# Storing the scaled probabilities in two-chunk pieces, and moving one block's split ahead of a wait

### Which function is being tuned?

```
q      = last_memory @ We.T                          # 256 x 512
k      = einsum('bsh,ih->bsi', all_memory, Ue)       # 256 x 200 x 512
score  = einsum('bsh,h->bs', tanh(q[:, None] + k), Ve[0])
attn   = softmax(score)
ctx    = einsum('bs,bsh->bh', attn, all_memory)
logits = concatenate([ctx, last_memory], 1) @ item_matrix_transpose   # 256 x 12500
logits = logits.at[rows, mask].set(-1e9)
out    = softmax(logits)
```

### What does the change do?

Two independent edits. The output pieces were two halves of chunk 0, then ten single chunks, then the last full chunk joined with the end of 106 items: 13 pieces. Now they are two halves of chunk 0, chunks 1 and 2, and from the fourth chunk on two chunks at a time, the last piece being the same as before: 9 pieces, with 4 KB in a run where there were 2 KB. Every third piece is ScalarE's, so it now has pieces of 256, 1024 and 1024 columns (before: 256 and three of 512), and VectorE has 256, 512, 512, 1024, 1024 and 618.

The split of block 1 is issued before the wait for the queries' copy, on ScalarE and on VectorE. The first round of VectorE's loop is written out, in the same order otherwise.

```diff
-        pieces = [slice(0, half), slice(half, WIDTH)] + [cols_of(c) for c in range(1, CHUNKS - 2)]
-        pieces.append(slice((CHUNKS - 2) * WIDTH, SIDE_ITEMS))
+        pieces = [slice(0, half), slice(half, WIDTH), cols_of(1), cols_of(2)]
+        pieces += [slice(c * WIDTH, min((c + 2) * WIDTH, SIDE_ITEMS)) for c in range(3, CHUNKS, 2)]
+        assert pieces[-1].stop == SIDE_ITEMS
...
             act.wait_ge(seconds_set, 3)
 
+            split_x(1, 0)
+            split_x(1, 1)
             act.wait_ge(q_copied, 1)
             tanh(0, 0)
             weigh_first(0)
-            split_x(1, 0)
-            split_x(1, 1)
             for m in range(1, KT):
                 tanh(0, m)
...
+            split_x(1, 0)
+            split_x(1, 1)
             dve.wait_ge(q_made, KT)
             nc.vector.tensor_copy(q_t[:], logit_ps[:, 0, 0:KT * B].rearrange("p (m b) -> p m b", m=KT)) \
                 .then_inc(q_copied, 1)
             dve.wait_ge(ve_loaded, 16)
             dve.wait_ge(seconds_set, 3)
-            for t in range(STEPS - 1):
-                if t > 0:
-                    fold_weighted(t - 1)
...
+            for m in range(1, KT):
+                weigh(0, m)
+            for t in range(1, STEPS - 1):
+                fold_weighted(t - 1)
```

More of the change, by code:

```diff
@@ L752, in _ @@
             dve.wait_ge(seconds_set, 3)
-            for t in range(STEPS - 1):
-                if t > 0:
-                    fold_weighted(t - 1)
-                    first_half = range(len(segments[t - 1]) // 2)
-                    second_half = range(len(first_half), len(segments[t - 1]))
+            for m in range(1, KT):
+                weigh(0, m)
+            for t in range(1, STEPS - 1):
+                fold_weighted(t - 1)
+                first_half = range(len(segments[t - 1]) // 2)
+                second_half = range(len(first_half), len(segments[t - 1]))
                 split_x(t + 1, 0)
-                if t > 0:
-                    split_folded(t - 1)
+                split_folded(t - 1)
                 split_x(t + 1, 1)
@@ L768, in _ @@
                 weigh(t, 1)
-                if t > 0:
-                    maximum(t - 1)
+                maximum(t - 1)
                 weigh(t, 2)
-                if t > 0:
-                    pool_memory(t - 1, first_half)
+                pool_memory(t - 1, first_half)
                 weigh(t, 3)
-                if 0 < t < STEPS - 2:
+                if t < STEPS - 2:
                     pool_memory(t - 1, second_half)
```

### What does the profiler show before the change?

How to read it: one execution, slowest core, us unless ns; L and a number is a source line. 1 busy time by engine, 2 the same in 40 slices (tenths; PEclk the granted TensorE clock), 3 DMA queues, 4 the chain that set the end, 5 groups by cost and what they waited for, 6 DMA issues and landing times.

```text
span 403.9 us, 5833 instructions; the slowest of 8 cores (398.6 to 403.9 us)
## 1 busy us (share of the span) xinstructions
PE 382.5 (95%) x1739; PEld 274.1 (68%) x1739; DVE 281.4 (70%) x1056; ACT 246.7 (61%) x692; POOL 90.5 (22%) x107
## 2 busy tenths in 40 slices
PE   5979999999999999999999999999999999999970
PEld 3968888688686888687686888686786885333330
DVE  1337788768868689868787688967898987422232
ACT  2257777767677677758667678667566675122232
POOL 4065312120322022211141131321333310100000
PEclk9698999999999999999999999999999999999995
DMA  7990384685437844485418845236525789999908
GB/s 197 351 347 32 109 257 157 209 248 202 156 124 246 273 183 173 170 311 183 159 77 313 267 163 196 99 123 234 181 74 206 275 289 315 337 341 343 322 1 317
DMA packets 18640, 86.46 MB, mean 214 GB/s; under 512 B 5648, under 2 KB 6576, under 8 KB 9392
## 3 DMA queue, kind: packets, MB, share of 16 engines
q1 hardware_dynamic: 15216, 81.19, 58.4%
q0 software_dynamic: 2384, 3.23, 2.9%
q10 hardware_dynamic: 1008, 1.66, 1.4%
HBM read 81.26 MB, written 4.81 MB: 213 GB/s over the span
## 4 chain that ended last, share of the span: by engine, by line
PE 84%; DVE 8%; ACT 3%; DMA 2%; issue 1%; ACTq 0%; DVEq 0%
PE k_ps L847 61%; PE logit_ps L891 20%; DVE x L692 3%; DMA ue_raw<-ue_l 2%; PE score_ps L874 1%; DVE weighted L676 1%; ACT k_ps L546 1%; PE logit_ps L901 1%; DVE x_lo_other L640 1%; ACT logits L624 1%; DVE neg_max L682 1%; ACT x_hi_now L496 0%; DVE weighted L652 0%; DVE x_lo_now L640 0%; ACT weighted L556 0%
## 5 line engine op out<-in xcount | busy, mean ns | idle before, releaser
L546 ACT ACTIVATE k_ps<-k_ps,q_t 128x200 f32<-128x200 f32 (+20 forms) x348 | 101.5, 353 | 38.5 <-PE k_ps L847 38.0
L450 POOL DMA_INDIRECT mask_bias<-masked_const,where x50 | 55.7, 1115 | 174.2 <-DMA mask_bias<-masked_const,where 172.4
L676 DVE SCALAR_TENSOR_TENSOR weighted<-k_ps,ve,weighted 128x512 f32<-128x512 f32 (+3 forms) x78 | 56.8, 728 | 50.5 <-ACT weighted L556 36.3
L891 PE MATMUL logit_ps<-items,cat 128*64 128x512 f32 (+1 forms) x416 | 86.5, 569 | 0.0
L847 PE MATMUL k_ps<-x_hi_other,ue_hi 128*128 128x512 f32 (+2 forms) x208 | 81.4, 391 | 4.1 <-DVE x_lo_other L645 4.1
L692 DVE CUSTOM_DVE_ANT_0 x<-x,attn 128x200 f32<-128x200 f32 (+16 forms) x336 | 85.0, 315 | 0.0
L847 PE MATMUL k_ps<-x_lo_other,ue_hi 128*128 128x512 f32 (+2 forms) x208 | 80.7, 388 | 0.0
L847 PE MATMUL k_ps<-x_hi_other,ue_lo 128*128 128x512 f32 (+2 forms) x208 | 80.7, 388 | 0.0
L847 PE MATMUL k_ps<-x_hi_now,ue_hi 128*128 128x512 f32 x192 | 76.4, 398 | 2.4 <-DVE x_lo_now L640 2.4
L847 PE MATMUL k_ps<-x_lo_now,ue_hi 128*128 128x512 f32 x192 | 75.4, 393 | 0.0
L847 PE MATMUL k_ps<-x_hi_now,ue_lo 128*128 128x512 f32 x192 | 75.4, 393 | 0.0
(11 more groups left out here) (106 smaller groups left out, 365.9 us busy)
## 6 DMA issues: line engine op xcount, KB each, us to landing
items<-items_l SPq DMA_DIRECT2D x48, 1024.0 KB, 10.9
x<-x_l SPq DMA_DIRECT2D x22, 1024.0 KB, 6.8
probs_out<-logits SPq DMA_DIRECT2D x7, 256.0 KB, 4.1
mask_bias<-logits POOLq DMA_DIRECT2D x1, 1562.5 KB, 11.9
mask_now<-mask_bias POOLq DMA_DIRECT2D x12, 128.0 KB, 4.2
we_raw<-we_l SPq DMA_DIRECT2D x1, 1024.0 KB, 11.1
x<-x_l SPq DMA_DIRECT2D x2, 512.0 KB, 12.4
items<-items_end SPq DMA_DIRECT2D x4, 212.0 KB
```

Source lines behind the costliest of these rows:

```text
L450: nc.gpsimd.indirect_dma_start(out=mask_bias, out_offset=bass.IndirectOffsetOnAxis(ap=where[:, j:j + 1], axis=0), in_=masked_const[0:B], i ...
L546: made = nc.scalar.activation(th[:, m, cols], th[:, m, cols], ACT.Tanh, bias=q_t[:, m, row:row + 1])
L676: nc.vector.scalar_tensor_tensor(w, th[:, m, cols], ve[:, m:m + 1], w, ALU.mult, ALU.add).then_inc(weighted_made, 1)
L891: made = nc.tensor.matmul(logit_ps[side * B:(side + 1) * B, bank, 0:w], cat[:, half * KT + k], items[slot][:, k, side, 0:w], start=(opens ...
```

### How fast was the old version?

| what | before |
|---|---|
| median of 3 runs | 405.15 us |
| profiled execution, its time and the span of its slowest core (core 1) | 405.71 us, 403.9 us |
| spans of the eight cores | 398.6 to 403.9 us |
| PE, DVE, ACT, POOL busy | 95%, 70%, 61%, 22% |
| PE's longest waits for another engine, from the trace | 4.1 us at the start, then 2.4 us for `x_lo_now` |
| all other waits of PE, together | 3.6 us, none over 1.0 us |
| loads of block 1 (two of 512 KB) | issued from 5.74 us on, 12.4 us to landing |
| ends of the trace | PE's last item product starts at about 389.9 us, scaling begins at 393.04 us |

### Did it help?

About level: a run takes 0.30% less time than it did.

| | before | after |
|---|---|---|
| median, 22 runs each | 405.01 us | 403.46 us |
| ratio, 95% interval | | 0.9970 (0.9958 to 0.9982) |
| profiled execution, and span of its slowest core | 405.71 us, 403.9 us (core 1) | 405.33 us, 403.5 us (core 0) |
| spans of the eight cores | 398.6 to 403.9 us | 398.5 to 403.5 us |
| mean over the eight cores: block 1's first product | 26.5 us | 25.55 us |

The kernel became faster by 0.30% (0.18 to 0.42), 1.2 us; 4.15 us had been forecast, and 403.46 lies just outside the range of 399.9 to 403.3. The profiled execution after is one of its longer ones (405.33 us against a median of 403.46), so the two profiles differ by less than the medians do. In some executions of any of these kernels the cores of one half of the chip (0 to 3, or 4 to 7) run longer; the medians here include them, the ratios and intervals leave them out.

A forecast was written before the change was run, and what follows sets the result against it. TensorE, busy 95% of the span, was taken to set the end. From 405.15 us, minus 2.3 (standstill), 1.7 (clock) and 0.3 (stores), came 400.85; predicted 401.0 us, between 399.9 and 403.3.

The forecast's parts named there:

- its two splits then fit into that idle time: Start, block 1: splits of about 1.0 us each (ScalarE) and 1.25 (VectorE) fit ScalarE's 8.7 us idle before the queries.
- 2.3 us of TensorE's standstill of 2.4 us before block 1 would go: TensorE before block 1, about 26.0 to 28.4 us: earlier splits leave only the weighing's wait, removing some 2.3 us.
- the low clock behind the standstill, 1.7 us, would go with it: TensorE from 29.8 us: clock of 0.59 over 4.2 us costs about 1.7 us, likeliest to go with the standstill.
- the queries' thin products: Rival for the clock fall near block 1: thin query products cause it, so the 1.7 us stay; no chance given.
- TensorE waits for nobody after this until the end: TensorE after block 1's gap: no later wait, so the gain of some 2.3 us should be kept.
- longer runs save 0.3 us at the stores: Output stores at the end, bound by DMA engines: longer runs save per-packet share, 0.3 us, with -0.3 to 0.8 possible.
- The feared slow drain: Stores: two-chunk pieces arrive late, last drain alone, over 3 us; with clock loss about 406.5 us; slower by over 0.3%: 0.02.

### Why was the prediction wrong?

**Outcome.** Forecast were 401.0 us and a gain of 4.15; measured were 403.46 against 405.01 us, a ratio of 0.9970 (0.9958 to 0.9982), faster by 1.2 us. The direction was right and the size was not.

**Main cause.** The splits of block 1 were put ahead of the queries' copy on VectorE. On cores whose queries are done before these splits are, five of the eight in the changed kernel's profile, the copy now waits for them, and with it tanh, the weighing and TensorE. On the slowest core of the changed kernel the queries were done at 19.5 us; the loads for the splits arrived at 19.6, the splits held VectorE until 23.0, the copy, tanh and weighing followed one after another, and TensorE stood still for 3.2 us before block 1 at 25.08, then ran nearly 6 us at half clock, which cost 2.9 us. With the whole change kept and only VectorE's copy put back before its splits, the kernel took 402.32 us, a ratio of 0.9928 (0.9892 to 0.9964). That interval and the whole change's overlap by a little. With half of GpSimd's mask scatter left out of both kernels, which takes away a second wait (below), the same edit moved the ratio from 0.9952 (0.9934 to 0.9969) to 0.9907 (0.9885 to 0.9930), and these intervals do not overlap: about 1.8 us lost to the copy's place, of the 2.9 us between forecast and measured gain.

**The step that failed: "its two splits then fit into that idle time".** The prediction let both splits of block 1 run while ScalarE waits for the queries, and took it that nothing else waits for them. The idle time of 8.7 us before the queries' arrival was read on one core, the slowest one before, whose queries ended at 23.7 us. The eight cores' queries end between 18.2 and 23.8 us, chiefly because the granted clock during the opening products differs: at full clock throughout on some cores, at half for up to 7 us on others. The loads arrive at about 19 to 21 us on nearly every core. On cores with late queries there are 3 to 4 us between the two, and the splits fit. On cores with early queries the loads come last, and what stands between them and block 1 decides: 4.0 us in the old kernel, 5.4 in the changed one, 3.5 with the copy put first. In nine profiles of the kernel and its variants 18 of 72 cores had full clock through the opening, at least one in each execution, and the time is that of the slowest of eight. The early cores used to be the fast ones (one of the old kernel started block 1 at 23.89 and had the shortest span, 398.6 us); the change made them slow ones (25.1 to 25.8) while it helped the late ones.

**That 2.3 us of TensorE's standstill of 2.4 us before block 1 would go: right on cores with late queries.** There the standstill is gone, and block 1 starts at 25.0 to 26.1 us. Over all eight cores the start moved by 0.95 us on average (26.5 to 25.55), not by 2.3.

**That the low clock behind the standstill, 1.7 us, would go with it: the mechanism was right, its share was not.** Seven of eight cores before had a half-clock stretch at block 1; where the change removed the standstill, the clock stayed at 1.00, and from block 1 to the first scaling these cores took 361.8 to 362.3 us, where the old kernel's cores with a half-clock stretch took 363.3 or more. Filling the standstill of the old kernel with ten spare products, with block 1 no earlier, also kept the clock up, on seven of eight cores, so the fall follows the standstill and not the queries' thin products. It does not follow every one: two cores with a standstill of 2.4 us, one of the old kernel and one of the kernel with the wide pieces alone, kept 1.00. The Trainium skill, page "TensorE: Matmul & The Clock Gate", section "What's actually happening", gives the engine 1.2 GHz after idling and 2.4 GHz after being busy. The traces agree with it in kind, with 0.50 granted behind most of the standstills and 1.00 where the gap was filled. In the changed kernel's profile the longer standstills of 3.2 to 4.8 us cost 2.4 to 2.9 us of clock.

**"TensorE waits for nobody after this until the end": missed.** The old kernel's slowest core already waited 0.9 us at the scores of the last full block, near 325 us; the changed kernel's slowest waited 1.5. That wait comes from mask additions on GpSimd which stretch a VectorE instruction from 0.36 to 1.32 us when they fall into a stretch where VectorE has no slack. With the first gap of the old kernel filled, two cores that had kept their clock at block 1 waited 2 us there and lost another 1.7 to the clock. With half of GpSimd's scatter left out, so that the additions come earlier, that wait vanished, and the old kernel took 403.94 us, a ratio of 0.9969. It takes part of any gain at the start, but with it gone the change still brought under 1 us.

**That longer runs save 0.3 us at the stores: seen in the DMA engines, not resolved in the time.** With the wide pieces alone the kernel took 405.20 us, 0.9996 (0.9972 to 1.0021). Packets fell from 1872 to 1296, and the stores held the engines for 8.4 to 8.6 us on all eight cores instead of 8.7 to 8.8. In the whole change's profile they held them for 8.6 to 9.2 us; two cores of the kernel with the old pieces and the early split had 9.5, so this is not the width's doing. The feared slow drain did not come either.

**Left open.** With the copy first and half of the scatter left out the kernel took 401.6 us, 2.3 to 2.5 us below the old kernel with the same half left out, where 4.15 had been forecast. That the rest is lost on cores with early queries is argued from the traces, not shown by a run: they still stand still for 2.6 to 3.2 us and lose 1.5 to 3.1 us to the clock, because the loads land at 20 to 21 us and ScalarE's two splits then run before tanh and weighing. An earlier load was not tried, nor only the first half of the split ahead. ScalarE's splits also stand behind its wait for the small weight vector `ve`, which is sent after them. On the changed kernel's slowest core the halves of block 1 landed at 18.2 and 19.5 us and `ve` at 19.6, so by these landings splits ahead of that wait would end about 1.2 us earlier (an estimate; no run has it). That the scatter's end varies by 68 us between cores and executions is seen, not explained.

### What carries over to other kernels?

Before an instruction is moved ahead of a wait in an in-order queue, read on every core when that wait ends and when the moved instruction's own inputs arrive; if the order of the two differs by core, the move trades one core's gain for another's loss, and the slowest core decides. Move only what the longer chain needs: here the 0.4 us copy on VectorE, which a whole chain waits for, belongs before 2.4 us of splits. When a wait has several conditions, look up when each was met: the trace names the last one to come, and here it named a half that the waiting product did not need. Price a removed standstill together with the low clock behind it, and a lengthened one too.

### What was not expected of the hardware?

- The cost of the half-clock stretch is not proportional to the standstill: about 1.7 us on five of the six cores of the old kernel that stood still for 2.4 us, and nothing on the sixth; 1.4 to 3.1 us behind standstills of 3.0 to 6.1 us; nothing behind ten of 0.5 to 1.6 us.
- In the opening products the low clock cost 0, 1.7 or 3.4 us, differing by core and execution of the same program; this moves the queries' end by more than the whole change was worth.
- One GpSimd addition of 128x512 cost VectorE about 1 us where it met a two-input instruction (0.36 us became 1.32). Cutting 25 of GpSimd's 50 small scatters moved the additions away from VectorE's full stretch and made the kernel 0.31% faster.
- The same 3.2 MB of stores held the DMA engines for 8.7 to 8.8 us with rows of 2 KB and for 8.4 to 8.6 us with rows of 4 KB, on every core of one profile each; in other profiles single cores had up to 9.6 us with either.
